# Statistics of a layer norm: refinement and shift moved from VectorE to GpSimd, with another order of the opening

**Trace summary.** How to read it: one execution, slowest core, us unless ns; L and a number is a source line. 1 busy time by engine, 2 the same in 40 slices (tenths; PEclk the granted TensorE clock), 3 DMA queues, 4 the chain that set the end, 5 groups by cost and what they waited for, 6 DMA issues and landing times.

```text
span 113.7 us, 3234 instructions
## 1 busy us (share of the span) xinstructions
PE 104.9 (92%) x1304; PEld 94.5 (83%) x1304; DVE 91.3 (80%) x207; ACT 66.1 (58%) x140; POOL 56.5 (50%) x59
## 2 busy tenths in 40 slices
PE   6960999799999999999999999999999999999990
PEld 6940977579878797969698999999998999999980
DVE  0749973979999999999783341999999999997961
ACT  5162560449595959595982252244499699998000
POOL 8959199905344352617097404000046719999300
PEclk9999656999999999999999999999999999999999
DMA  2899700599499979800000000000000001666795
GB/s 85 248 357 175 197 5 12 135 355 324 69 152 153 164 94 136 133 6 0 0 0 0 6 0 6 6 6 0 6 6 6 3 0 49 215 213 219 265 334 186
DMA packets 29053, 12.30 MB, mean 108 GB/s; under 512 B 19270, under 2 KB 29040, under 8 KB 29040
## 3 DMA queue, kind: packets, MB, share of 16 engines
q1 hardware_dynamic: 29040, 12.11, 44.6%
HBM read 7.78 MB, written 4.33 MB: 106 GB/s over the span
## 4 chain that ended last, share of the span: by engine, by line
PE 87%; DMA 4%; DVE 4%; ACT 1%; SPq 1%; issue 0%
PE y_ps L753 10%; PE xT_ps L753 10%; PE pT_ps L666 8%; PE pT_ps L658 8%; PE pT_ps L659 7%; PE o_ps L682 7%; PE o_ps L683 7%; PE xT_ps L648 5%; DMA W<-in_L_attn_W_dram 4%; PE pT_ps L766 2%; PE xT_ps L700 2%; DVE xn L497 2%; PE pT_ps L774 2%; PE pT_ps L768 2%; PE xT_ps L766 2%; PE o_ps L766 2%
## 5 line engine op out<-in xcount | busy, mean ns | idle before, releaser
L280 POOL TENSOR_TENSOR x<-x,ffn 128x512 f32<-128x512 f32 x16 | 20.3, 1295 | 26.7 <-ACT ffn L334 26.7
L286 POOL TENSOR_TENSOR lo<-p,hi 128x512 fp32r<-128x512 f32 x14 | 18.0, 1300 | 18.4 <-ACT hi L410 18.4
L488 DVE STREAM_TRANSPOSE p<-pT_ps 128x512 f32<-128x512 f32 x16 | 16.6, 1110 | 5.2 <-PE pT_ps L666 5.2
L305 ACT ACTIVATE xn<-x,shift,rstd 128x256 f32<-128x256 f32 x26 | 13.7, 591 | 7.8 <-DVE shift L475 7.8
L584 DVE STREAM_TRANSPOSE p<-T 128x512 f32<-128x512 f32 x16 | 16.9, 1089 | 0.0
L682 PE MATMUL o_ps<-wT,hi 128*128 128x256 f32 x64 | 16.2, 291 | 0.0
L683 PE MATMUL o_ps<-wT,lo 128*128 128x256 f32 x64 | 15.5, 281 | 0.0
L658 PE MATMUL pT_ps<-hi,W1h 128*128 128x512 f32 x32 | 13.8, 433 | 0.7 <-ACT hi L327 0.7
L440 DVE BATCH_NORM_STATS2 stats<-x 128x6 f32<-128x256 f32 x32 | 11.3, 411 | 3.5 <-DMA x<-n_L_attn_input_data_dram 3.5
L659 PE MATMUL pT_ps<-hi,W1l 128*128 128x512 f32 x32 | 13.6, 425 | 0.0
L327 ACT ACTIVATE hi<-xT_ps 128x512 fp32r<-128x512 f32 x16 | 9.3, 588 | 6.2 <-PE xT_ps L700 6.2
(11 more groups left out here) (97 smaller groups left out, 215.2 us busy)
## 6 DMA issues: line engine op xcount, KB each, us to landing
out_dram<-x SPq DMA_DIRECT2D x15, 256.0 KB, 2.2
x<-n_L_attn_input_data_dram SPq DMA_DIRECT2D x7, 512.0 KB, 6.3
T<-padded_taps SPq DMA_DIRECT2D x8, 256.0 KB
x<-n_L_attn_input_data_dram SPq DMA_DIRECT2D x2, 256.0 KB, 2.8
W<-in_L_attn_W_dram SPq DMA_DIRECT2D x2, 256.0 KB, 4.8
ffn<-in_L_ffn_weight_dram SPq DMA_DIRECT2D x1, 256.0 KB, 5.8
out_dram<-x SPq DMA_DIRECT2D x2, 128.0 KB, 2.0
T<-padded_taps SPq DMA_DIRECT2D x4, 56.0 KB
```

Of the source, the lines that this page charges most:

```text
L280: nc.gpsimd.tensor_tensor(at, at, ffn[u][:, :].rearrange("p (t c) -> p t c", t=2), ALU.add).then_inc(ffn_added[u], 1)
L286: nc.gpsimd.tensor_tensor(ylo[h][k % PAIRS][:, :], yT[h][:, k * N:(k + 1) * N], yhi[h][k % PAIRS][:, :].bitcast(f32), ALU.subtract).then_i ...
L305: return nc.scalar.activation(xn[j][:, t, :], x[:, k * CH + t, :], ACT.Identity, bias=shift[j][:, t:t + 1], scale=rstd[j][:, t:t + 1])
L488: V.transpose(dst.rearrange("p r b n -> p (b n) r"), pT_ps[h][:, :].rearrange("p (n i) -> p n i", i=L)[:, :, ::-1]).then_inc(p_done[h], 1)
```

**Timings so far.**

- median of 3 runs: 115.04 us
- profiled execution: 115.59 us, span 113.7 us
- PE busy: 104.9 us (92%)
- DVE busy: 91.3 us (80%)
- ACT busy: 66.1 us (58%)
- POOL busy: 56.5 us (50%)
- granted PE clock, 9 to 12 us / 12 to 13 / 13 to 19 / 19 to 20 / from 20 on: 1.00 / 0.72 / 0.50 / 0.87 / 1.00
- transposes of chunks 3, 4, 5, 6, 7 start on PE: 32.4, 38.3, 44.3, 50.2, 56.1 us
- `x_low`, both halves, on DVE: 1.28 us
- POOL's copy of 128x80 / sum of 128x512: 0.25 us / 1.27 us

**Computes.**

```python
xn = (x - mean(x)) / sqrt(var(x) + 1e-5)               # x: (2, 2048, 256), float32
p = xn @ W1 + bias1
band = causal convolution over time, per channel, of p with memory_weights[1:]   # 40 taps
p = band + memory_weights[0] * (sum of p over all time - sum of p over the band)
attn = p @ W2 + bias2
delta = 0.7 * mean(abs(weight))
tern = where(weight > delta, 1, where(weight < -delta, -1, 0))
ffn = einsum("bsd,od->bso", xn, tern * alpha) + bias
out = x + attn + ffn
```

**Change tried.**

- For chunks 1 to 7 the Newton step and the shift run on POOL (`newton`, with two products prepared from mean and variance), with their own semaphores; the reciprocal stays on DVE. In POOL's list `newton(k + 3)` stands ahead of the two `add_ffn(k)`. Chunk 0 keeps the old steps on DVE.
- `W1l`, the low part of W1, and the ternary weight are made by DVE. POOL clears pieces 7 to 10 of `T` after chunk 0's tiles have been normalised by DVE, and pieces 11 to 15 after chunk 2's.
- PE's opening becomes `project(0)`, ternary transposes, the products with the taps, half of `feed_forward(0)`, transposes of chunk 1, the other half, `project(1)`, transposes of chunk 2. The lists of ACT and DVE follow, and the ternary weight is loaded ahead of x's chunk 1.

```diff
             sp.dma_start(ident[:, :], ident_in).then_inc(ident_loaded, 16)
+            sp.dma_start(w, w_in.rearrange("(h p) d -> p h d", p=P)).then_inc(w_loaded, 16)
             load_x(1)
-            sp.dma_start(w, w_in.rearrange("(h p) d -> p h d", p=P)).then_inc(w_loaded, 16)
             sp.dma_start(mw[0:TAPS + 1, :], mw_in).then_inc(mw_loaded, 16)
...
+            def newton(k):
+                j = k % 2
+                pool.wait_ge(agg_done, turn(k))
+                nc.gpsimd.tensor_scalar(vareps[j][:, :], meanvar[j][:, :, 1], EPS, None, ALU.add).then_inc(moments_done, 1)
+                nc.gpsimd.tensor_scalar(negmean[j][:, :], meanvar[j][:, :, 0], -1.0, None, ALU.mult).then_inc(moments_done, 1)
+                pool.wait_ge(rinv_done, turn(k))
+                nc.gpsimd.tensor_tensor(square[j][:, :], rinv[j][:, :], rinv[j][:, :], ALU.mult).then_inc(square_done, 1)
+                pool.wait_ge(moments_done, 2 * k)
+                pool.wait_ge(square_done, k)
+                nc.gpsimd.tensor_tensor(newt[j][:, :], vareps[j][:, :], square[j][:, :], ALU.mult).then_inc(product_done, 1)
+                pool.wait_ge(product_done, k)
+                nc.gpsimd.tensor_scalar(newt2[j][:, :], newt[j][:, :], -0.5, 1.5, ALU.mult, ALU.add).then_inc(factor_done, 1)
+                pool.wait_ge(factor_done, k)
+                nc.gpsimd.tensor_tensor(rstd[j][:, :], newt2[j][:, :], rinv[j][:, :], ALU.mult).then_inc(rstd_by_pool, 1)
+                pool.wait_ge(rstd_by_pool, k)
+                nc.gpsimd.tensor_tensor(shift[j][:, :], negmean[j][:, :], rstd[j][:, :], ALU.mult).then_inc(shift_by_pool, 1)
             clear_T(range(0, 7))
-            pool.wait_ge(W1h_done, 1)
-            nc.gpsimd.tensor_tensor(W1l[:, :, :], W1[:, :, :], W1h[:, :, :].bitcast(f32),
-                                    ALU.subtract).then_inc(W1l_done, 1)
+            pool.wait_ge(xn_first[1], 2)
             clear_T(range(7, 11))
-            pool.wait_ge(delta_done, 2)
-            nc.gpsimd.tensor_scalar(wneg, w, delta[:, 1:2], None, ALU.is_lt).then_inc(wneg_done, 1)
-            nc.gpsimd.tensor_scalar(tern, w, delta[:, 0:1], None, ALU.is_gt).then_inc(wneg_done, 1)
-            pool.wait_ge(wneg_done, 2)
-            nc.gpsimd.tensor_tensor(tern, tern, wneg, ALU.subtract).then_inc(tern_done, 1)
+            newton(1)
...
+            newton(2)
+            pool.wait_ge(xn_first[1], 6)
             clear_T(range(11, G // GS))
             for k in range(CHUNKS):
+                if k + 3 < CHUNKS:
+                    newton(k + 3)
                 for u in range(2):
...
-                act.wait_ge(shift_done, turn(k) if k else 1)
+                if k:
+                    act.wait_ge(shift_by_pool, k)
+                else:
+                    act.wait_ge(shift_done, 1)
                 if k >= 2:
...
             def normalise(k, j):
-                act.wait_ge(shift_done, turn(k))
+                act.wait_ge(shift_by_pool, k)
                 act.wait_ge(xT_mm[KH - 1], k - 1)
...
             root(turn(1), 1)
+            act.wait_ge(wT_mm, 1)
+            nc.scalar.activation(wT[:, :, :], y_ps[1][:, :].rearrange("p (h o) -> p h o", h=KH),
+                                 ACT.Copy).then_inc(wT_done, 1)
+            normalise_first(1, 1)
...
                                  ACT.Copy, scale=-1.0).then_inc(pads_done, 1)
-            normalise_first(1, 1)
+            act.wait_ge(small_loaded, 16 * 3)
+            take_ffn(0, [0])
             x_high(1)
+            take_ffn(0, [1])
             root(turn(2), 0)
-            act.wait_ge(wT_mm, 1)
-            nc.scalar.activation(wT[:, :, :], y_ps[1][:, :].rearrange("p (h o) -> p h o", h=KH),
-                                 ACT.Copy).then_inc(wT_done, 1)
             normalise_first(2, 0)
-            act.wait_ge(small_loaded, 16 * 3)
-            take_ffn(0)
...
-            def x_low(k):
-                for h in range(KH):
+            def x_low(k, halves=range(KH)):
+                for h in halves:
                     dve.wait_ge(hi_done[h], k + 1)
...
-                dve.wait_ge(shift_done, turn(k))
+                if k:
+                    dve.wait_ge(shift_by_pool, k)
+                else:
+                    dve.wait_ge(shift_done, 2)
                 if k >= 2:
...
             normalise_rest(0, 0)
-            def invert_fully(k, j):
-                invert(turn(k), j)
-                newton_a(turn(k), j)
-                newton_b(turn(k), j)
-                newton_c(turn(k), j)
-                shifts(turn(k), j)
-            statistics(1, 1)
-            x_low(0)
-            invert_fully(1, 1)
+            dve.wait_ge(W1h_done, 1)
+            V.tensor_tensor(W1l[:, :, :], W1[:, :, :], W1h[:, :, :].bitcast(f32), ALU.subtract).then_inc(W1l_done, 1)
+            dve.wait_ge(x_loaded[1], 16)
+            tile_statistics(1, 1, range(2))
+            x_low(0, [0])
+            tile_statistics(1, 1, range(2, CH))
+            x_low(0, [1])
+            aggregate(1, 1, range(CH))
+            dve.wait_ge(delta_done, 2)
+            V.tensor_scalar(wneg, w, delta[:, 1:2], None, ALU.is_lt).then_inc(wneg_done, 1)
+            dve.wait_ge(wneg_done, 1)
+            V.scalar_tensor_tensor(tern, w, delta[:, 0:1], wneg, ALU.is_gt, ALU.subtract).then_inc(tern_done, 1)
+            invert(turn(1), 1)
+            to_filter_layout(0, 0)
             normalise_rest(1, 1)
-            to_filter_layout(0, 0)
             to_filter_layout(0, 1)
-            dve.wait_ge(x_loaded[2], 16)
-            tile_statistics(2, 0, range(2))
-            x_low(1)
-            tile_statistics(2, 0, range(2, CH))
-            aggregate(2, 0, range(CH))
-            invert_fully(2, 0)
+            statistics(2, 0)
+            x_low(1, [0])
+            invert(turn(2), 0)
+            x_low(1, [1])
             normalise_rest(2, 0)
...
                 to_filter_layout(k, 1)
-                if more >= 2:
-                    newton_a(turn(k + 2), j)
-                    newton_b(turn(k + 2), j)
-                    newton_c(turn(k + 2), j)
-                    shifts(turn(k + 2), j)
                 if more >= 1:
...
-                for t in (0, 2, 1, 3):
+                for t in range(CH):
                     pe.wait_ge(xn_first[t // 2], 2 * k + t % 2 + 1)
...
+            pe.wait_ge(W1h_done, 1)
+            pe.wait_ge(W1l_done, 1)
+            project(0)
+            pe.wait_ge(tern_done, 1)
+            for d in range(KH):
+                for o in range(KH):
+                    last = nc.tensor.transpose(y_ps[1][:, d * D + o * P:d * D + (o + 1) * P], tern[:, o, d * P:(d + 1) * P], ident[:, :])
+            last.then_inc(wT_mm, 1)
             pe.wait_ge(mw_loaded, 16 * 3)
...
             last.then_inc(taps_mm, 1)
-            pe.wait_ge(W1l_done, 1)
-            pe.wait_ge(W1h_done, 1)
-            project(0)
+            pe.wait_ge(wT_done, 1)
+            feed_forward(0, [0])
             first_transposes(1, 1)
-            project_high(1)
-            pe.wait_ge(tern_done, 1)
-            for d in range(KH):
-                for o in range(KH):
-                    last = nc.tensor.transpose(y_ps[1][:, d * D + o * P:d * D + (o + 1) * P], tern[:, o, d * P:(d + 1) * P], ident[:, :])
-            last.then_inc(wT_mm, 1)
-            project_low(1)
-            pe.wait_ge(wT_done, 1)
-            feed_forward(0)
+            feed_forward(0, [1])
+            project(1)
             first_transposes(2, 0)
             feed_forward(1)
             for k in range(2, CHUNKS - 1):
```

More of the change, by code:

```diff
@@ L108, in fsmn_ternary_layer @@
         shift = [sb(f"shift{j}", [P, CH]) for j in range(2)]
+        vareps = [sb(f"vareps{j}", [P, CH]) for j in range(2)]
+        negmean = [sb(f"negmean{j}", [P, CH]) for j in range(2)]
+        square = [sb(f"square{j}", [P, CH]) for j in range(2)]
         ident = sb("ident", [P, P])
@@ L166, in fsmn_ternary_layer @@
         shift_done, xn_done = sem("shift_done"), sem("xn_done")
+        moments_done, square_done = sem("moments_done"), sem("square_done")
+        product_done, factor_done = sem("product_done"), sem("factor_done")
+        rstd_by_pool, shift_by_pool = sem("rstd_by_pool"), sem("shift_by_pool")
         xn_first = [sem(f"xn_first{e}") for e in range(2)]
```

**Outcome.** The edit saved 4.2% of the run time.

The changed kernel takes 110.63 us (median of 4 runs, 110.44 to 111.14) against 115.44 us for the kernel before in the same call (115.04 to 116.51): a ratio of 0.958, with a 95% interval of 0.950 to 0.966. In a later call it took 110.59 us against 115.29 us, 0.961 (0.957 to 0.967).

A forecast was written before the change was run, and what follows sets the result against it. The prediction took PE to bound the kernel, late in two places: the opening and the later periods. It summed 115.0 - 1.2 - 1.3 = 112.5 us, with 110.8 to 114.8 as the range.

The forecast's parts named there:

- the direction: Whole kernel: faster, 112.5 us; chance of faster by over 2% 0.52, within 2% 0.40, slower by over 2% 0.08.
- the contention as its source: Opening: DVE is slow beside POOL's `W1l` and clearing; taking both off POOL brings chunk 0's tiles some 2 us earlier.
- The Newton operation of 0.58 us: Opening: a Newton operation on DVE takes 0.58 us or less elsewhere, against 0.94 beside POOL's `W1l`.
- I keep about 1.2 us when chunk 3 is transposed: Opening: of the earlier tiles and `project(0)`, about 1.2 us of gain remains at chunk 3's transposes.
- the longer row of steps behind it: Opening: chunk 2's normalising waits for a longer row of steps on ACT, DVE and POOL, costing part of the gain.
- more if the clock doesn't fall to 0.50: Opening: more than about 1.2 us is kept at chunk 3's transposes if the clock stays up; no size given.
- the later periods: Later periods of 5.93 us: POOL gives the shift about 0.8 us earlier, PE's wait goes, 4 periods of 0.32 make 1.3 us.
- The way to slower: Later periods: POOL's operations cost about 0.5 us each, the shift comes 0.5 us later, `add_ffn` holds up ACT; 117 us.
- The sum: Whole kernel: 115.0 less 1.2 in the opening and 1.3 in the later periods gives 112.5 us; filter and output only shifted.

**Why the prediction was wrong, and what made the kernel faster.**

**The main cause, outright.** Most of the gain comes from POOL being silent while DVE normalises chunk 0. Before, POOL made `W1l` (the low part of W1) and cleared a part of `T` (the band matrix) right then; DVE's Newton operation took 0.94 us in place of 0.16 and its two tiles 2.54 us in place of 0.74, PE waited 3.03 us, and its granted clock fell to 0.50 (1.2 GHz) for 6.8 us. With only that POOL work put back, the changed kernel took 115.06 us in place of 110.63, where the kernel before took 116.29 in the same call. With only that work taken out of DVE's way in the kernel before, chunk 3 was transposed at 29.00 us in the trace of the fastest run, against 32.37 before and 29.04 in the changed kernel; the whole kernel took 113.74 us against 116.29, as its clock still fell. With 7 small matmuls in PE's waits besides, the clock stayed up and it took 112.23 us against 115.25. The trace of that run, counted from ACT's first use of W1 to the end of the span, is as long as the changed kernel's (102.6 and 102.7 us; 107.1 before).

**Right: the direction, and the contention as its source.** The prediction read the two slow DVE operations beside POOL's as the cost that the change takes away, and expected the tiles some 2 us earlier and `project(0)` at 10.5 to 11.5 us. They came 3.1 us earlier (done at 8.7 in place of 11.8), 0.5 us of it from W1's earlier landing, and `project(0)` started at 10.05, a lead of 4.19 us. The Newton operation of 0.58 us that the prediction took as the measure from elsewhere was itself beside POOL: it ended with one of POOL's feed-forward sums (35.54 and 35.52 us), and the other small DVE products around it took 0.16 each. What the SBUF — State Buffer page of the Trainium skill says in its section "Who interferes with whom", that a DVE instruction with two SBUF inputs contends with a POOL instruction that reads SBUF and not with one that only writes it, agrees with these rows: the Newton product (0.94 us) ended with POOL's `W1l`, and DVE's own `W1l` took 0.69 us beside POOL's clearing, as DVE's low part of W2, of the same size, does later.

**The step that failed: "I keep about 1.2 us when chunk 3 is transposed".** It was 3.33 us. The prediction had found a lead of about 3 us at `project(0)`, the start of chunk 0's projection, and cut it down, for the longer row of steps behind it and on the guess that the clock would fall as before ("more if the clock doesn't fall to 0.50" was named and not priced). Two things went otherwise. The clock stayed at 1.00 in all eight runs of the changed kernel (0.997 to 1.00), where PE's waits behind the tiles were 0.8 us at most until chunk 3; with POOL's work put back PE waited 2.6 us and the clock fell; in the trace of before, `project(0)` ran at 0.43 us a matmul where it takes 0.23 now, and that is 2.4 us for its 12 (12 x 0.20). And the feared row of steps cost 2 us only at its very end: the lead was 5.34 us at chunk 2's transposes. There POOL gave some back, in the changed kernel's timeline:

```profile
21.45 3.46 POOL L262 MEMSET T<- 128x768 f32 x5 [0.83 <-DVE xn L525]
24.99 0.23 POOL L268 TENSOR_SCALAR vareps<-meanvar 128x4 f32<-128x4 f32 x1
...
26.67 0.20 POOL L280 TENSOR_TENSOR shift<-negmean,rstd 128x4 f32<-128x4 f32 x1
...
29.04 1.09 PE L672 MATMUL xT_ps<-ident,xn 128*128 128x128 f32 x8 [1.27 <-ACT xn L326]
```

Chunk 3's reciprocal was ready at 24.16 us, POOL was clearing until 24.91, and PE waited 1.27 us for the tiles. Whether clearing these pieces later would save that wait was not tried.

The price of the clock, from the start of `project(0)` to chunk 3's transposes, was 0.9 to 2.0 us by the pairs that come nearest to it. In the changed kernel the stretch takes 19.0 us, and 21.0 with POOL's work put back and the clock down to 0.59 in the mean from 12.4 to 19.2 us. In the kernel before it takes 18.1 us, and 16.3 with the clock held up by small matmuls. With POOL quiet in the kernel before it takes 17.5 us at a clock of 0.50 for 3.1 us, and 16.6 with the clock held up. The clock is not all that differs within a pair, as the other engines have more or less of a lead on PE. That the clock follows how busy PE has been of late, and has two levels, stands in the page TensorE: Matmul & The Clock Gate of the Trainium skill, Part 1; the rows here agree, with stretches at 1.00 and at 0.50 (a value between them is the mean of a stretch with a change in it), and each fall stood behind waits of PE.

**The new order of the opening.** Of itself it gained nothing that these runs show: with the old order, POOL quiet and the clock held up by small matmuls, it took 21.5 us from ACT's first use of W1 to chunk 3's transposes, with the new order 22.9. Moving the ternary weight's load forward was worth 1.0 us by the medians (111.57 us with the old order of loads against 110.59), which the scatter of the runs (110.63 to 112.36 and 110.06 to 111.17) leaves open. Where that load came late ACT waited 1.70 us for it and PE 1.2, and the two runs whose clock fell took 112.14 and 112.36 us, the two others 110.63 and 111.00. Whether the new order is what lets PE go without fill matmuls was not tried by itself; with the old order and a quiet POOL the clock did fall, to 0.50 from 12.4 to 15.5 us.

**Right: the later periods.** Foretold were four periods shorter by 0.32 us each, 1.3 us; the traces give 22.43 us for the four in place of 23.72, 1.29 us. POOL's five dependent operations take 1.38 us from the first's start to the last's end, at 0.20 each and about 0.09 between, and ACT's normalising starts 0.8 us earlier against chunk 3's transposes (2.99 us after them, before 3.79) and 1.3 us earlier in the next period (2.48 against 3.80). The reason was put only half right: behind PE's 0.38 us of waiting stood DVE's full round, with DVE busy for 22.58 of the 23.72 us and for 17.44 of 22.43 in the changed kernel. With the steps back on DVE in the changed kernel, DVE's round is 5.91 us again, the four periods take 23.66 us together, and the kernel took 112.71 us, 2.1 us more (1.6 by the traces, counted from ACT's first use of W1). Not all of that is the round: DVE's small products stand still beside POOL's sums (1.07 and 1.20 us for 4 columns), chunk 3 is later by 0.7 us counted from W1's first use, and the period behind it takes 6.88 us in place of 5.65, with PE at half clock from 30 to 32 us. Moving the steps takes them out of the way of POOL's sums as well as out of DVE's round.

**The way to slower** asked for 0.5 us an operation on POOL. They took 0.20, PE waited for none of the tiles of chunks 4 to 7, and so `add_ffn` behind them held PE nowhere in these periods.

**The sum.** 1.2 + 1.3 us were forecast, 3.3 + 1.3 + 0.3 measured. The single effects measured by taking one thing back (4.4 us for POOL's work beside chunk 0, 2.1 for the Newton steps, 1.0 for the loads, the first two between different calls) add up to more than 4.8; each of them let the clock fall in some or all of its runs, so they don't simply add. One rival stays open: ACT's first use of W1 came at 5.65 to 6.43 us in the five traces of the changed kernel and its variants and at 6.17 to 7.61 in the five of the kernel before and its variants. The load was issued at the same time in all, and the order of the loads doesn't explain it. The means are 5.96 and 6.98 us, so W1's landing may carry up to 1 us of the 4.8, and 0.5 us in the two profiled executions compared here.

**What to carry to other kernels.**

Where a small operation of DVE takes several times what the same one takes elsewhere, look at what POOL does in that moment, and move POOL's work out of the stretch on which everything waits; that was worth more here than the new order of all engines and the Newton steps on POOL together, which without it left the kernel at 115.06 us (116.29 before, in the same call). Price a wait of PE twice: the wait, and the half clock behind it. And before a load is called unimportant, see who stands behind its first reader in that engine's list.

**What the hardware showed that was not expected.**

A DVE operation of the two-tile normalising stood still not for one POOL instruction but for a whole row of them: in the trace of before, the first of the two tiles started at 9.25 us, within POOL's four clearings of 0.74 us each (8.55 to 11.32), just behind the start of the second (9.22), and took 2.22 us; the second tile took 0.40. With the work put back in the changed kernel it was the same (2.22 us, clearing from 7.84 to 10.62). The SBUF — State Buffer page of the Trainium skill, section "Who interferes with whom", says that `tensor_scalar` can be in a mode in which it contends with POOL, and that the loser is blocked for the winner's whole instruction; here it lasted through that clearing and the two behind it, to the end of the row, and the measurement decides. POOL's row of clearings in the trace of before, beside DVE's 9.25 to 11.79:

```profile
8.55 2.77 POOL L256 MEMSET T<- 128x768 f32 x4
```

The times of one program go with its mean granted clock, though not by it alone: the kernel before took 115.8 us and more at a mean granted clock of 0.955 or 0.956, mostly 115.0 to 115.8 (113.79 to 116.55 in all) at 0.968 to 0.970, and 113.02 in the one run at 0.983. The changed kernel, with 0.997 to 1.00 in all eight runs, stays within 110.06 and 111.17 us.
